# A cap of two loads under way on the load queue of a wavelet reconstruction kernel

**Profiler page.** One profiled execution on the slowest core, in us unless ns is written; L12 is line 12 of the kernel. 1 busy time (PEld: TensorE's weight loads), 2 busy tenths in 40 slices (PEclk: granted clock), 3 DMA queues, 4 the chain that ended last, 5 costly groups with the idle time before them and its releaser, 6 DMA issues.

```text
span 423.8 us, 14958 instructions; the slowest of 8 cores (415.1 to 423.8 us)
## 1 busy us (share of the span) xinstructions
PE 360.6 (85%) x6200; PEld 347.8 (82%) x6200; DVE 243.9 (58%) x535; ACT 196.1 (46%) x376; POOL 20.4 (5%) x42
## 2 busy tenths in 40 slices
PE   0000897999999989999997989999999789999996
PEld 0000887999998989999997988999999689999996
DVE  2788755996655519974627519974665313333334
ACT  0010053444445595433435594444447567455461
POOL 0000300000000000000000000000000000000000
PEclk9999998999999999999998999999999989999999
DMA  7999999959999999999999999999997644566624
GB/s 203 325 336 337 342 342 322 300 134 367 329 323 297 276 326 304 321 330 321 324 318 288 320 247 334 337 319 340 324 327 249 192 164 154 211 235 229 227 103 200
DMA packets 17922, 119.47 MB, mean 282 GB/s; under 512 B 2496, under 2 KB 3008, under 8 KB 6976
## 3 DMA queue, kind: packets, MB, share of 16 engines
q1 hardware_dynamic: 13392, 86.01, 66.1%
q0 software_dynamic: 4464, 32.51, 19.1%
HBM read 84.95 MB, written 33.55 MB: 280 GB/s over the span
## 4 chain that ended last, share of the span: by engine, by line
PE 76%; DMA 9%; SPq 5%; issue 5%; DVE 3%; ACT 1%; DVEq 0%; ACTq 0%
PE ps_hw L415 49%; PE ps_c L392 26%; DMA x_ring<-x 9%; SPq L285 3%; SPq L287 2%; ACT z L478 1%; DVE records L525 1%; PE ps_stat L354 1%; DVE dev L593 0%; PE ps_stat L369 0%; DVE resid L656 0%; DVE dev L597 0%; DVE sums L562 0%; DVE dev L595 0%; SPq L271 0%
## 5 line engine op out<-in xcount | busy, mean ns | idle before, releaser
L415 PE MATMUL ps_hw<-m_hw,z 128*64 128x112 f32 (+1 forms) x3296 | 235.2, 266 | 3.5 <-issue 3.0
L478 ACT ACTIVATE z<-ps_c 64x448 f32<-64x448 f32 (+1 forms) x310 | 157.0, 507 | 156.8 <-PE ps_c L392 153.0
L415 PEld LDWEIGHTS ps_hw<-m_hw,z 128*64 128x64 f32 (+1 forms) x3296 | 218.2, 152 | 9.1 <-issue 5.1
L656 DVE TENSOR_TENSOR resid<-ps_hw,resid 128x496 f32<-128x496 f32 (+2 forms) x160 | 99.0, 619 | 135.4 <-PE ps_hw L415 133.1
L392 PE MATMUL ps_c<-mc_full,x_ring 115*64 115x96 f32 x2816 | 140.0, 248 | 11.2 <-issue 8.7
L392 PEld LDWEIGHTS ps_c<-mc_full,x_ring 115*64 115x64 f32 x2816 | 127.6, 138 | 16.6 <-issue 16.2
L525 DVE BATCH_NORM_STATS2 records<-x_ring 128x6 f32<-128x512 f32 (+1 forms) x192 | 114.1, 637 | 25.8 <-DMA x_ring<-x 25.7
L346 POOL DMA_DIRECT2D out<-resid x31 | 16.7, 537 | 349.2 <-DVE resid L660 349.2
L354 PE MATMUL ps_stat<-shares,ones 128*128 128x18 f32 (+1 forms) x16 | 3.4, 291 | 33.6 <-DVE shares L567 33.6
L354 PEld LDWEIGHTS ps_stat<-shares,ones 128*128 128x128 f32 x16 | 2.6, 203 | 34.4 <-issue 33.8
L423 PE MATMUL ps_hw<-ones 128*128 128x128 f32 x64 | 9.7, 324 | 11.1 <-DVE records L525 11.1
(11 more groups left out here) (27 smaller groups left out, 24.7 us busy)
## 6 DMA issues: line engine op xcount, KB each, us to landing
resid<-resid_in SPq DMA_DIRECT2D x32, 1024.0 KB, 15.7
out<-resid POOLq DMA_DIRECT2D x31, 1024.0 KB, 11.8
x_ring<-x SPq DMA_DIRECT2D x18, 1408.0 KB, 14.9
x_ring<-x SPq DMA_DIRECT2D x6, 896.0 KB, 13.6
x_ring<-x SPq DMA_DIRECT2D x8, 640.0 KB, 19.8
x_extra<-extra SPq DMA_DIRECT2D x4, 1200.0 KB, 21.1
x_ring<-x SPq DMA_DIRECT2D x6, 768.0 KB, 18.8
x_ring<-x SPq DMA_DIRECT2D x8, 512.0 KB, 16.4
```

Of the source, the lines that this page charges most:

```text
L415: mm = nc.tensor.matmul(ps_hw[g % BANKS_HW][at:at + step, i * OWN:i * OWN + N1], z[:, FIRST[j] + i, at:at + step], m_hw[:, (n + 1) % 2, :] ...
L478: ins = nc.scalar.activation(to[:, :, q, :], src[q * 64:q * 64 + 64, 0:n * CO].rearrange("p (n c) -> p n c", c=CO), ACT.Copy)
L656: ins = nc.vector.tensor_tensor(r, src[:, 0:size], r, ALU.add)
```

**Starting point.**

| | before |
|---|---|
| time, median of 3 runs | 426.54 us (425.47 to 432.86) |
| time of the profiled execution | 425.36 us |
| its span (slowest core; cores 415.1 to 423.8) | 423.8 us |
| PE (matmul) busy | 360.6 us, 85% |
| DVE busy | 243.9 us, 58% |
| ACT busy | 196.1 us, 46% |
| moved by DMA | 119.47 MB, mean 282 GB/s |
| share of the last chain | PE 76%, DMA 9%, SPq 5% |

**Task.**

```python
# x: (4, 256, 256, 256) float32, h: the 8 taps of DB4
def _recon_axis(s, w, h0, h1, axis):      # s, w: low and high halves along the axis
    x = jnp.stack([s, w]); x = jnp.moveaxis(x, axis + 1, -1)
    x = jnp.concatenate([x[..., N - P:], x], axis=-1)[..., 1:]        # wraps round
    up = jnp.stack([jnp.zeros_like(x), x], axis=-1).reshape(...)      # upsampled by 2
    y = _corr_valid(up[0], h0) + _corr_valid(up[1], h1)
    return jnp.moveaxis(y, -1, axis)

def _L0_conv_ref(x, h):
    out = x
    for axis in range(1, x.ndim):         # height, width, channels
        s, w = jnp.split(out, 2, axis=axis)
        out = _recon_axis(s, w, h0, h1, axis)
    return out

# _gn: group norm over 32 groups of 8 channels, without weights
x = x + _L0_conv_ref(_gn(x), L0_conv_h)
```

**Change tried.** From the first residual on, each load is entered in a list. Ahead of the issue of a load, SyncE waits for the semaphore of the load two places ahead of it in that list. The first two residuals have none and do not wait. The loads of the first batch and the constants are issued before the list begins. Sizes, order, buffers and the waits for free buffers stay.

```diff
+LOADS_UNDER_WAY = 2
...
+            under_way = []
+
+            def next_load(loaded, count):
+
+                if len(under_way) >= LOADS_UNDER_WAY:
+                    sp.wait_ge(*under_way[-LOADS_UNDER_WAY])
+                under_way.append((loaded, count))
+
             def load_x(v):
...
                 at = PRODUCT0[FRONT_RANGES] * P if v >= RING and v % UNITS in FRONT else 0
+                next_load(x_loaded[v % RING], 16 * (v // RING + 1))
                 sp.dma_start(x_ring[v % RING][:, at:], x[v // UNITS, v % UNITS, :, at:]).then_inc(x_loaded[v % RING], 16)
...
             def load_front(v):
...
                 at = PRODUCT0[FRONT_RANGES] * P
+                next_load(front_loaded[v % UNITS], 16 * (v // UNITS))
                 sp.dma_start(x_ring[v % RING][:, 0:at], x[v // UNITS, v % UNITS, :, 0:at]
                              ).then_inc(front_loaded[v % UNITS], 16)
...
                     sp.wait_ge(extra_used, b)
+                if b >= 1:
+                    next_load(extra_loaded, 16 * (b + 1))
                 sp.dma_start(x_extra[:, :], extra[b]).then_inc(extra_loaded, 16)
...
                     sp.wait_ge(stored[s], 16 * (v // RS))
+                next_load(resid_loaded[s], 16 * (v // RS + 1))
                 sp.dma_start(resid[s][:, :], resid_in[v // UNITS, v % UNITS]).then_inc(resid_loaded[s], 16)
```

**After the run.** Run time went up by 1.7%.

| | before | after |
|---|---|---|
| time, median of 10 runs each | 425.86 us (422.05 to 463.13) | 432.78 us (428.0 to 461.73) |
| ratio to before | | 1.0171, 95% interval 1.013 to 1.0212 |
| time of the profiled execution | 425.36 us | 428.21 us |
| spans of the 8 cores | 415.1 to 423.8, mean 418.4 us | 419.0 to 426.7, mean 423.9 us |
| PE busy on the slowest core, share of the last chain | 360.6 us, 76% | 360.6 us, 54% |

The kernel is slower by 1.7%. The ratio leaves out executions in which one die ran disturbed, which the ranges still hold. In the two profiled executions the mean core is 5.5 us longer.

What follows compares the result with a forecast made beforehand. The prediction took TensorE to bound the kernel from about 54 us on, with the DMA engines full as well. Three gaps of 0.5 us at batch borders made 426.5 + 1.5 = 428 us, range 422 to 439.

Steps and rivals of the forecast that it cites:

- What bounds the kernel: From about 54 us on, TensorE bounds the kernel: busy 29.85 of 30 us between 270 and 300 us.
- That the start would not suffer: At the start, the first batch's loads precede everything that waits, so the first product starts as before; no loss.
- The pairs of a unit and a residual: Loads of x and residuals in turn: 4.4 us of residual outlasts a 2.0 us round trip, so nothing is lost.
- The step that failed: Full loads: with two under way, the next arrives in the queue before the last runs dry; nothing lost.
- The term that was mis-sized: Behind the front parts, taken as 512 KB, at three borders of batches: short gaps of about 0.5 us each.
- That lateness at the closing unit counts in full: At the unit closing a batch's statistics, lateness delays TensorE's sums in full: three times 0.5 us.
- The forecast's strongest rival: At batch ends, uneven DMA engines land each closing load 4.2 us later, three times: 439 us; slower by over 2%: 0.26.

Runs made afterwards that it cites:

- all eight combinations: Cap of two on none, any or all of the first seven loads, the parts and the full loads, against the kernel before: ratios 0.9991 to 1.0171.
- the first four runs: Against the kernel before: cap of three, 0.9998; cap of two with parts free, 1.0137; on parts only, 1.0005; only up to the eighth unit, 1.011.

**Why the prediction was near in time and wrong in a step.**

**The main cause.** With two loads under way, each next one waiting for a landing, the load queue runs dry for moments at the start and at the heads of the batches, where the loads are small, in a kernel whose DMA engines have hardly a spare moment elsewhere (a mean share of 0.98 from 48 to 288 us before the change, 0.96 after). In that time the mean core moved 73.8 MB with the cap and 75.5 MB without, by windows of 12 us averaged over the eight cores. The missing 1.8 MB would take 5.6 us at 320 GB/s, an estimate. The load that closes a batch's statistics comes late, and TensorE must wait for their sums: these reached it at 322.2 us instead of 317.8 at the third border (mean core). A cap of three loads, with its waits in the same places but one load deeper, has no measurable loss (ratio 0.9998, 0.9965 to 1.003), which shows that it is the shallow queue.

**What bounds the kernel**, TensorE, was read rightly. Its work is the same, and what was lost is time in which it waited or ran at the lower clock. Its busy time is 360.6 us on the slowest core in both profiles, but those are two different cores; on the mean core it rose from 357.4 to 358.8 us. The other 4.1 of the 5.5 us are waiting.

**That the start would not suffer** was forecast because the loads of the first batch are issued ahead of everything that now waits. It held for the first products: the first channel matrix came at 52.5 us on the mean core, 52.3 before. But what the loads lose there was put at nothing, and the DMA share fell from 1.00 to 0.87 between 48 and 60 us (mean core), some 1.6 us of the engines' time. On core 2 the share of the DMA engines dropped to 0.83 at 53 to 56 us, where it had been 1.01, and no store was there to fill in (the first is issued at 73 us). With the cap on the first seven loads of the list alone (four residuals, two units, the second batch's extra values) this cost nothing (ratio 0.9991, 0.9944 to 1.0038), and the engines used slack at 84 to 96 us, where their share rose from 0.73 to 0.97. With the cap going on to the eighth unit it cost 1.1% (0.7 to 1.5), while the same stretch without the first seven cost nothing (ratio 0.9964, 0.9926 to 1.0002).

**The pairs of a unit and a residual.** The forecast said that a cap of two "loses nothing" on them, by comparing the 4.4 us that a residual takes in the queue with a 2.0 us round trip. For the pairs themselves this held: with the change the DMA share on the mean core is 1.00 from 96 to 132 us and 0.99 from 180 to 240 us, the same as before.

**The step that failed** is to carry this over to all full loads. The wait is on two places ahead, so behind a part of 512 KB it is in effect a cap of bytes (at the head of each batch two units come in two parts each, of 896 and 512 KB), and the first whole units of each batch stand behind such parts. With only the whole units, their residuals and the extra values capped, core 2 had a DMA share of 0.84 from 72 to 84 us (0.99 before), the time rose by 0.5% (0.05 to 1.0), and the mean core took 3.0 us more (1.6 to 4.4). Adding these loads' cap to that of the first seven or of the parts raised the ratio from 0.9991 to 1.0137 and from 1.0005 to 1.0108. The forecast's sum also looked at the margin of one transfer, not at whether a lost moment can be made good later.

**The term that was mis-sized** is the gap behind the parts, put at 0.5 us for each of three batch heads. On core 2 the one from 162 to 168 us has shares of 0.72, 0.12 and 0.79, which leaves 2.7 us of six idle (2 x 0.28 + 2 x 0.88 + 2 x 0.21). On the mean core the share fell from 0.99 and 1.01 to 0.85 and 0.94 over the 24 us of the second head, some 2.5 us, and from 1.00 and 1.01 to 0.89 and 0.94 at the third, some 2.2 us. The forecast called the front parts 512 KB long; they are 896 KB, and the 512 KB are the rest parts, one of which was all that stood behind the last front part. And yet the parts alone, capped, cost nothing that shows (ratio 1.0005, 0.9967 to 1.0042). That a gap becomes time only when others have used up the reserve, the loads that have landed ahead of their use, fits this, but is argued and not shown.

**That lateness at the closing unit counts in full**, the unit whose load completes a batch's statistics, was right at the third border, and still short of the mark. TensorE's idle time before the three sums went from 0.3 to 3.5 us on the mean core. Behind it came a cost that the forecast hadn't: on core 2, at the third border, the granted clock fell to 0.50 after 3.44 us of idling, and 116 matmuls took 11.32 us where they had taken 8.49. Over the three borders this stretch is 2.0 us longer on the mean core. The Trainium skill, TensorE: Matmul & The Clock Gate, section "What's actually happening", has an idle matrix engine go back to half its clock; this trace agrees, with 0.50 from 322 to 326 us.

**Why few microseconds, and not 13.** The forecast's strongest rival had each closing load 4.2 us later, three times, for 439 us. The last statistics came 6.0 us later on core 2 at the third border, but at the second the sums came no later on the mean core (226.8 us, 226.6 before): there most of the lag was still covered. The measured loss, 1.7%, is between the forecast's central 0.4% and the rival's 2.9%. That the forecast is only 5 us off is in part luck: it had the gaps at the second and third batch head four to five times too short and left out those at the start, but it counted all of them in full, and part of them was covered. The rival's reason was that the 16 DMA engines do not run level. In the gap at 162 to 166 us their mean share sank step by step (0.86, 0.45, 0.19, 0.04 in half microseconds at 162.5, 163.5, 164.5 and 165.5) and came back at once, as it would if they ran dry one after another; the profile has no share for each engine, so this is not shown. How much of the 1.7% it makes was not tried, and the three-deep cap would mend it as well.

**What stays open.** A lag that sums up and is covered up to a point fits the times of all eight combinations. The bytes of single traces do not rank them: by 288 us the mean core had moved 74.0 MB with only the parts capped, nearly as little as with the change (73.8), and yet that kernel's times are those of the kernel before. Nor is the lag made by the added waits alone: with the cap on only up to the eighth unit, the deficit against the cap of three grew from 0.6 MB at 156 us to 1.6 MB at 288, while nothing waited for a landing (one trace of each). That a late TensorE frees the buffers late, and so delays loads in turn, would explain it, but no run separates it. No run varied the reserve itself, for instance by a longer or shorter ring, so its size isn't measured. Most single steps between the combinations are within their intervals.

**What to carry to other kernels.**

Count what may be under way in bytes, and at its smallest: when a landing lets the next load go, what is left under way at the narrowest place must last until that load's first bytes. Here one more load of about 1 MB made the whole difference. A gap in a queue whose engines are otherwise full is not paid where it is made; look for the next stretch with slack (here at 84 to 96 us, where the share before was 0.73), and if there is none, follow it to the next load that something waits for. And that a part of a change costs nothing alone is no proof that it is free: the three pieces cost 0.5% one by one and 1.7% together.

**What was not expected of the hardware.**

Shorter waits in the queue brought no earlier landing: loads of x took 10.8 us from issue to landing instead of 14.9, and VectorE waited for them for 39.4 us instead of 16.0. Here the time from issue to landing told how much stood in the queue, and not how fast it ran.

The 32 KB store at the end of the kernel shows what a small transfer takes from issue to landing: 2.0 to 2.5 us on the eight cores before the change (2.0 on core 3), 2.0 to 3.4 after it. The Trainium skill, DMA: Bandwidth & Descriptors, section "Anatomy of one DMA — SWDGE (gpsimd) path", has a fixed cost of about 2.0 us for each transfer, most of it the confirmation that the last byte has landed; that is for another way of issuing than this store uses, and the 2.0 us agree with it.

On the chip of the first four runs the same kernel before took 429.06 us and on another 424.82, a difference of 1.0%, which is more than several of the effects told of here; only ratios to the kernel before on the same chip bear comparing.
